# Two-layer latent model on one core: the key norms of the first cross attention as a product with ones, a logarithm and an exponential

### Which function is being tuned?

```python
def rmsnorm(x, gamma, eps=1e-08):
    n = jnp.linalg.norm(x, axis=-1, keepdims=True) * x.shape[-1] ** (-0.5)
    return x / jnp.maximum(n, eps) * gamma
xn = layernorm(x, ln_x_g, ln_x_b)          # context, 64 x 257 x 256
ln = layernorm(latents, ln_l_g, ln_l_b)    # latents, 64 x 32 x 256
q = (ln @ Wq).reshape(b, m, h, d).transpose(0, 2, 1, 3)      # 16 heads of 64
kv = jnp.concatenate([xn @ Wkv, ln @ Wkv], axis=1)
...
qn = rmsnorm(q, qn_g) * scale
kn = rmsnorm(k, kn_g)
sim = jnp.einsum('bhid,bhjd->bhij', qn, kn)
...
attn = jax.nn.softmax(sim.astype(jnp.float32), axis=-1).astype(sim.dtype)
out = jnp.einsum('bhij,bhjd->bhid', attn, v)
```

### What was edited?

The keys' squares are multiplied with a matrix of ones, 64 rows by 32 columns for each head, in 16 products on tiles of the array. Their output has the sum for a key and head on all 32 query rows of that head, in the layout of the scores. ACT takes the logarithm of sum/64 from PSUM and the exponential of -1/2 of it straight into `rkb`, POOL limits it to 1e8. The copies and transposes of the sums, the scaling, the power, the split, the spreading product and the matrices `heads` and `sel` are gone. The third and fourth part of the keys go to other PSUM banks than before, the sums lie in banks 6 and 7, POOL takes the inverse deviations of the context rows first in a step, and the last term of the first half of the mixing product comes after two terms of the second half. Tables of ACT are loaded by hand.

```diff
@@ -163,24 +163,6 @@
         return self.nc.vector.tensor_scalar(out, self.kit.X[:, n, :], self.m.mv[:, n, 0:1], rstd, ALU.subtract, ALU.mult)
 
 
-def thirds(ap):
-
-    halves = ap.rearrange("p t (i x) -> p (t i) x", i=2)
-    return [halves[:, :, 8 * i:8 * i + 8] for i in range(3)]
-
-
-def split3(nc, pool, parts, rest, value, done, count, passed):
-
-    nc.gpsimd.tensor_copy(parts[0], value).then_inc(done, 1)
-
-    pool.wait_ge(done, count + 1)
-    nc.gpsimd.tensor_tensor(rest, value, parts[0], ALU.subtract).then_inc(done, 1)
-    hold(pool, done, count + 2, passed)
-    nc.gpsimd.tensor_copy(parts[1], rest).then_inc(done, 1)
-    pool.wait_ge(done, count + 3)
-    nc.gpsimd.tensor_tensor(parts[2], rest, parts[1], ALU.subtract).then_inc(done, 1)
-
-
 def past(engine, sem, value):
 
     if not isinstance(value, int) or value > 0:
@@ -201,14 +183,15 @@
         self.m = kit.buffers(
             stack, q=([P, self.QB, NP_, S], F32), kT=([P, 2, NP_, NK], F32), mask=([P, 2, NK], BF16), one=([P, P], BF16), tails=([P, 2, D], F32R),
             raw=([P, 2, KF, D], F32), stats=([P, KF, 6], F32), mv=([P, 2, KF, 2], F32), rstd=([P, 2, KF], F32), rows=([P, self.RB, KF, D], F32),
-            x_hi=([P, 2, FC, ROWS], F32R), x_lo=([P, 2, FC, ROWS], F32R), ksq=([P, NP_, ROWS], F32), sums=([P, ROWS], F32), ss=([P, KF * H], F32), rk=([P, KF * H], F32),
-            rest=([P, KF * 2, H // 2], F32), rk3=([P, KF, P], BF16), rkT=([P, ROWS], BF16), rkb=([P, HC, NK], F32))
-        self.s = kit.sems(stage, "set stats aggr eps rstd cent rows rT_ps x_hi x_lo k_ps kT ksq last_k sum_ps sums ssT_ps ss rk rk3 rkT_ps rkT spread_ps rkb score x_add "
+            x_hi=([P, 2, FC, ROWS], F32R), x_lo=([P, 2, FC, ROWS], F32R), ksq=([P, NP_, ROWS], F32), ones=([P, S], F32),
+            lns=([P, HC, ROWS], F32), rkb=([P, HC, NK], F32))
+        self.s = kit.sems(stage, "set stats aggr eps rstd cent rows rT_ps x_hi x_lo k_ps kT ksq last_k sum_ps lns root rkb score x_add "
                           "passed_dve passed_pool")
         self.raw_in, self.stack_in = kit.pair(stage, "raw_in"), kit.pair(stage, "stack_in")
         self.batch_in = kit.several(stage, "batch_in", self.QB)
 
-        self.rows_bank, self.norm_bank, self.key_bank = kit.psum(4), kit.psum(5), [kit.psum(6), kit.psum(7)]
+        self.rows_bank, self.key_bank = kit.psum(4), [kit.psum(i) for i in (6, 7, 6, 5)]
+        self.sum_bank = kit.bank[3]
 
     def raw(self, engine, n, j):
         engine.dma_start(self.m.raw[:, j % 2], self.kit.dram.ctx[n, 0:self.ROWS, :].rearrange("(c p) d -> p c d", p=P)).then_inc(self.raw_in[j % 2], 16)
@@ -230,7 +213,7 @@
 
     kit, nc, m, s, wk = front.kit, front.kit.nc, front.m, front.s, front.weights.mk
     RB, KEYS, ROWS, NK = front.RB, front.KEYS, front.ROWS, front.NK
-    rows_bank, norm_bank, key_bank, raw_in = front.rows_bank, front.norm_bank, front.key_bank, front.raw_in
+    rows_bank, key_bank, raw_in = front.rows_bank, front.key_bank, front.raw_in
 
     def norm_stats(n, k, loads):
 
@@ -268,36 +251,24 @@
         if not isinstance(n, int) or n >= 2:
             dve.wait_ge(s.s_ps, n * HC + (-HC))
         dve.wait_ge(s.k_ps, n * KEYS + (i + 1))
-        nc.vector.tensor_copy(m.kT[:, k, 2 * i:2 * i + 2, 0:ROWS], banks[i % 2].rearrange("p (a r) -> p a r", a=2)).then_inc(s.kT, 1)
-
-    def key_sums(n):
-        dve.wait_ge(s.ssT_ps, n + 1)
-
-        past(dve, s.rk, n)
-        nc.vector.tensor_scalar(m.ss[:].rearrange("p (t m c) -> p t c m", t=KF, c=BT), norm_bank[:, ROWS:2 * ROWS].rearrange("p (t c x) -> p t c x", t=KF, c=BT)[:, :, :, 0:HC],
-                                1.0 / DH, 1e-16, ALU.mult, ALU.max).then_inc(s.ss, 1)
-
-    return named(dict(norm_stats=norm_stats, norm_rows=norm_rows, rows_low=rows_low, keys=keys, key_sums=key_sums))
+        nc.vector.tensor_copy(m.kT[:, k, 2 * i:2 * i + 2, 0:ROWS], banks[i].rearrange("p (a r) -> p a r", a=2)).then_inc(s.kT, 1)
+
+    return named(dict(norm_stats=norm_stats, norm_rows=norm_rows, rows_low=rows_low, keys=keys))
 
 
 def keyed_pool(front, pool):
 
     kit, nc, m, s, wk = front.kit, front.kit.nc, front.m, front.s, front.weights.mk
     RB, KEYS, ROWS, NK = front.RB, front.KEYS, front.ROWS, front.NK
-    rows_bank, norm_bank, key_bank, raw_in = front.rows_bank, front.norm_bank, front.key_bank, front.raw_in
+    rows_bank, key_bank, raw_in = front.rows_bank, front.key_bank, front.raw_in
 
     def rstd(n, k):
         hold(pool, s.aggr, (n + 1) * KF, s.passed_pool)
         inv_root(nc, pool, kit.neg_half[:, 0:KF], m.rstd[:, k, :], m.mv[:, k, :, 1], 1.0, LN_EPS, ALU.add, s.eps, n + 1, s.rstd)
 
-    def key_norms(n):
-        pool.wait_ge(s.ss, n + 1)
-        nc.gpsimd.tensor_tensor(m.rk[:], m.ss[:], kit.neg_half[:, 0:KF * H], ALU.pow).then_inc(s.rk, 1)
-        hold(pool, s.rk, n + 1, s.passed_pool)
-
-        if not isinstance(n, int) or n > 0:
-            hold(pool, s.rkT_ps, n, s.passed_pool)
-        split3(nc, pool, thirds(m.rk3[:]), m.rest[:], m.rk[:].rearrange("p (t h) -> p t h", t=KF * 2), s.rk3, n * 4, s.passed_pool)
+    def limit(n):
+        pool.wait_ge(s.root, n + 1)
+        nc.gpsimd.tensor_scalar(m.rkb[:, :, 0:ROWS], m.rkb[:, :, 0:ROWS], 1e8, None, ALU.min).then_inc(s.rkb, 1)
 
     def last_key(n, k):
 
@@ -305,14 +276,14 @@
             hold(pool, s.s_ps, n * HC + (-HC), s.passed_pool)
         nc.gpsimd.tensor_copy(m.kT[:, k, :, ROWS + S:NK], kit.last_kT[:, :, bass.ds(n, 1)]).then_inc(s.last_k, 1)
 
-    return named(dict(rstd=rstd, key_norms=key_norms, last_key=last_key))
+    return named(dict(rstd=rstd, limit=limit, last_key=last_key))
 
 
 def keyed_scalar(front, act):
 
     kit, nc, m, s, wk = front.kit, front.kit.nc, front.m, front.s, front.weights.mk
     RB, KEYS, ROWS, NK = front.RB, front.KEYS, front.ROWS, front.NK
-    rows_bank, norm_bank, key_bank, raw_in = front.rows_bank, front.norm_bank, front.key_bank, front.raw_in
+    rows_bank, key_bank, raw_in = front.rows_bank, front.key_bank, front.raw_in
 
     def rows_high(n, k):
         act.wait_ge(s.rT_ps, n + 1)
@@ -327,31 +298,26 @@
         past(act, s.sum_ps, n)
         nc.scalar.activation(m.ksq[:, 2 * i:2 * i + 2, :], m.kT[:, k, 2 * i:2 * i + 2, 0:ROWS], ACT.Square).then_inc(s.ksq, 1)
 
-    def key_sums(n):
+    def log(n, banks=front.sum_bank):
+
         act.wait_ge(s.sum_ps, n + 1)
-        past(act, s.ssT_ps, n)
-        nc.scalar.copy(m.sums[:], norm_bank[:, 0:ROWS]).then_inc(s.sums, 1)
-
-    def norms_T(n):
-        act.wait_ge(s.rkT_ps, n + 1)
-        past(act, s.spread_ps, n * 2)
-        nc.scalar.copy(m.rkT[:], norm_bank[:, 0:ROWS]).then_inc(s.rkT, 1)
-
-    def spread(n):
-
+        past(act, s.root, n)
+        nc.scalar.activation(m.lns[:].rearrange("p (r h) x -> p h r x", h=2), banks.rearrange("p h (r x) -> p h r x", r=2), ACT.Ln, scale=1.0 / DH).then_inc(s.lns, 1)
+
+    def root(n):
+
+        act.wait_ge(s.lns, n + 1)
         past(act, s.score, n * HC)
-        for i in range(2):
-            act.wait_ge(s.spread_ps, n * 2 + (i + 1))
-            nc.scalar.copy(m.rkb[:, 2 * i:2 * i + 2, 0:ROWS], key_bank[i].rearrange("p (c r) -> p c r", c=2)).then_inc(s.rkb, 1)
-
-    return named(dict(rows_high=rows_high, key_squares=key_squares, key_sums=key_sums, norms_T=norms_T, spread=spread))
+        nc.scalar.activation(m.rkb[:, :, 0:ROWS], m.lns[:], ACT.Exp, scale=-0.5).then_inc(s.root, 1)
+
+    return named(dict(rows_high=rows_high, key_squares=key_squares, log=log, root=root))
 
 
 def keyed_tensor(front, pe):
 
     kit, nc, m, s, wk = front.kit, front.kit.nc, front.m, front.s, front.weights.mk
     RB, KEYS, ROWS, NK = front.RB, front.KEYS, front.ROWS, front.NK
-    rows_bank, norm_bank, key_bank, raw_in = front.rows_bank, front.norm_bank, front.key_bank, front.raw_in
+    rows_bank, key_bank, raw_in = front.rows_bank, front.key_bank, front.raw_in
 
     def rows_T(n, b):
         pe.wait_ge(s.rows, (n + 1) * KF)
@@ -366,60 +332,35 @@
 
     def keys(n, k, i, banks=key_bank):
         pe.wait_ge(s.x_hi, n + 1)
-        if i >= 2:
-            pe.wait_ge(s.kT, n * KEYS + (i - 1))
-        elif not isinstance(n, int) or n >= 2:
-
-            pe.wait_ge(s.rkb, n * 2 + (i - 3))
-        elif n == 1:
-            pe.wait_ge(s.kT, KEYS + (i - 1))
+        if i == 2:
+            pe.wait_ge(s.kT, n * KEYS + 1)
+        elif i == 0 and n > 1:
+
+            pe.wait_ge(s.lns, n)
         for a in range(2):
             pr = 2 * i + a
             terms = [(w, x, f) for w, x in ((wk.wk_hi, m.x_hi), (wk.wk_lo, m.x_hi), (wk.wk_hi, m.x_lo)) for f in range(FC)]
             for at, (w, x, f) in enumerate(terms):
                 if i == 0 and a == 0 and at == 2 * FC:
                     pe.wait_ge(s.x_lo, n + 1)
-                mm = nc.tensor.matmul(banks[i % 2][:, a * ROWS:(a + 1) * ROWS], w[:, f, pr * P:(pr + 1) * P], x[:, k, f, :],
+                mm = nc.tensor.matmul(banks[i][:, a * ROWS:(a + 1) * ROWS], w[:, f, pr * P:(pr + 1) * P], x[:, k, f, :],
```

(191 more changed lines are left out.)

3 lines of the change are left out of this document (removed).

### What does the profiler show before the change?

The page is one execution under the profiler, slowest core; times in us unless marked ns, Lnnn a source line. Parts: engine busy times, 40 slices in busy tenths (PEclk is TensorE's granted clock), DMA queues, the critical chain, the costliest instruction groups (busy, mean ns, idle before and its releaser), DMA issues. The chain is left out here.

```text
span 2532.3 us, 63976 instructions
## 1 busy us (share of the span) xinstructions
PE 2396.0 (95%) x24375; PEld 1871.1 (74%) x24394; DVE 1717.8 (68%) x4016; ACT 1254.4 (50%) x2934; POOL 1475.8 (58%) x1656
## 2 busy tenths in 40 slices
PE   7999999999999999999777999699999999999998
PEld 3557787878787888887455578588888888887566
DVE  6887868686868686865576844466556656644886
ACT  4656656565656565655342323254454445444333
POOL 6867757676767676765673245575466446322455
PEclk9999999999999999999898999799999999999999
DMA  5341211111111111110103359452234234210001
GB/s 195 142 146 42 64 36 47 36 47 36 46 37 44 39 41 41 42 37 15 31 4 115 129 183 306 155 159 83 68 100 99 68 79 100 63 53 30 3 4 36
DMA packets 225072, 190.01 MB, mean 75 GB/s; under 512 B 89473, under 2 KB 212930, under 8 KB 224770
## 3 DMA queue, kind: packets, MB, share of 16 engines
q1 hardware_dynamic: 211330, 154.45, 20.6%
q0 software_dynamic: 9216, 27.28, 4.6%
q10 hardware_dynamic: 4224, 4.20, 0.5%
HBM read 151.53 MB, written 34.31 MB: 73 GB/s over the span
## 5 line engine op out<-in xcount | busy, mean ns | idle before, releaser
L295 POOL TENSOR_TENSOR rk<-ss,neg_half 128x32 f32<-128x32 f32 x64 | 348.0, 5437 | 247.6 <-DVE ss L277 247.6
L1887 PE MATMUL banks<-rowsT,qk 128*128 128x257 f32 x1024 | 245.3, 382 | 0.6 <-ACT qk L1812 0.6
L328 ACT ACTIVATE ksq<-kT 128x512 f32<-128x512 f32 x256 | 161.1, 629 | 161.2 <-DVE kT L271 161.1
L271 DVE COPY kT<-banks 128x512 f32<-128x512 f32 x256 | 177.0, 692 | 61.0 <-PE banks L382 56.3
L382 PE MATMUL banks<-x_hi,wk_hi 128*128 128x256 f32 x1024 | 213.2, 289 | 1.1 <-DVE kT L271 1.0
L1887 PEld LDWEIGHTS banks<-rowsT,qk 128*128 128x128 f32 x1024 | 190.9, 192 | 27.7 <-ACT qk L1812 0.8
L382 PE MATMUL banks<-x_hi,wk_lo 128*128 128x256 f32 x1024 | 206.4, 283 | 0.0
L382 PE MATMUL banks<-x_lo,wk_hi 128*128 128x256 f32 x1024 | 205.3, 282 | 0.1
L1275 ACT ACTIVATE score<-score,ntop 128x289 f32<-128x289 f32 x256 | 135.4, 530 | 113.1 <-DVE ntop L1139 112.9
L1700 POOL DMA_INDIRECT parts<-scratch_expert,address x128 | 134.2, 1049 | 90.8 <-DVE residual L1593 45.6
L1730 POOL CAST r_hi<-diff 128x512 fp32r<-128x512 f32 x64 | 41.4, 647 | 236.7 <-PE banks L1913 233.8
(11 more groups left out here) (377 smaller groups left out, 6464.1 us busy)
## 6 DMA issues: line engine op xcount, KB each, us to landing
rowsT<-in_ctxT SPq DMA_DIRECT2D x64, 257.0 KB
wgu<-in_expert_gu SPq DMA_DIRECT2D x64, 256.0 KB, 3.8
rows<-in_ctx SPq DMA_DIRECT2D x64, 256.0 KB
raw<-in_ctx SPq DMA_DIRECT2D x61, 256.0 KB
scratch_qT<-qT SPq DMA_DIRECT2D x16, 512.0 KB, 2.6
scratch_kT<-kT SPq DMA_DIRECT2D x16, 512.0 KB, 3.1
q<-scratch_qT SPq DMA_DIRECT2D x64, 128.0 KB
kT<-scratch_kT SPq DMA_DIRECT2D x64, 128.0 KB
```

Source lines behind the costliest of these rows:

```text
L271: nc.vector.tensor_copy(m.kT[:, k, 2 * i:2 * i + 2, 0:ROWS], banks[i % 2].rearrange("p (a r) -> p a r", a=2)).then_inc(s.kT, 1)
L295: nc.gpsimd.tensor_tensor(m.rk[:], m.ss[:], kit.neg_half[:, 0:KF * H], ALU.pow).then_inc(s.rk, 1)
L328: nc.scalar.activation(m.ksq[:, 2 * i:2 * i + 2, :], m.kT[:, k, 2 * i:2 * i + 2, 0:ROWS], ACT.Square).then_inc(s.ksq, 1)
L1887: mm = nc.tensor.matmul(score[h][:, c - h * HALF, 0:CTX], m.qk[:, f, j, c * BT:(c + 1) * BT, :].rearrange("p h q -> p (h q)"), m.rowsT[:, ...
```

### What were the times without the change?

| what | value |
|---|---|
| median of 3 runs | 2532.25 us (2527.24 to 2532.91) |
| span of the profiled execution | 2532.3 us |
| PE busy | 2396.0 us (95%) |
| PEld busy | 1871.1 us (74%) |
| DVE busy | 1717.8 us (68%) |
| ACT busy | 1254.4 us (50%) |
| POOL busy | 1475.8 us (58%) |
| `cross_keyed` | from about 197 us to about 1180 us |
| from one batch's scores to the next, within a group | 14.17 us (737.78 to 751.95) |
| from 400 to 600 us | PE busy 200.00, DVE 147.35, ACT 117.32, POOL 130.94 us; granted clock 1.00 |

### Faster or slower?

| | before | after |
|---|---|---|
| median | 2530.47 us (4 runs, 2527.24 to 2532.91) | 2492.17 us (4 runs, 2490.63 to 2494.5) |
| span of the profiled execution | 2532.3 us | 2490.6 us |
| first mask product of the stage's scores | 197.32 us | 197.54 us |
| the same of batch 63 | 1187.63 us | 1148.71 us |
| a step inside a group | 14.16 to 14.18 us, one of 14.28 | 13.49 to 13.57 us, seven of 13.65 to 13.88 |

The account below looks back on a forecast made before the run. It took TensorE's almost gapless queue to bound the 64-batch stage. 62 x 0.75 = 46 us of steps and 5 us at the front made 51 us less, 2481 us, in a range from 2462 to 2503 us.

Parts of the forecast that it names:

- GpSimd's power of 5.43 us is not the limit: In the 64-batch stage, GpSimd loses a 5.43 us power; its wait for the sums shows it wasn't the limit.
- the new key sums cost as much as the old: In TensorE's queue each batch, 16 products on 64x32 tiles take about 1.0 us, like the old sums: saving about nil.
- A saving of 0.75 us a batch: Net shortening of each batch's step in the 64-batch stage: 0.75 us, counted as 62 x 0.75 = 46 us.
- The two transposes of the sums: Removed from TensorE's queue each batch: 0.34 us less the drain that stays, so about 0.28 us saved.
- idle times of 0.17 and 0.21 us: TensorE's gaps around the spreading product each batch, claimed to go in part.
- The two small bf16 products ahead of the probabilities' transposes: Removed from TensorE's queue each batch (745.17 to 745.24): 0.07 us saved.
- ScalarE's exponential push the last squares and VectorE's remainders back: In each batch, the new exponential delays the last squares, and VectorE's remainders with them, by some 0.2 us.
- A gain of 5 us in the front of the first two batches: Before the stage's steps, a chain of transposes and spreading with the second power behind it: 5 us gained in all.
- the minimum on GpSimd: New cast-like GpSimd instruction in each batch, put at about 1.2 us.
- ScalarE's long passes put the softmax chain last: Rival in each batch: costs 1 us where 0.8 is saved, time near 2545 us; chance of slower 0.04.

### Why was the prediction right, and where its terms were off?

**The main cause.** The first cross attention takes 64 batches in steps that are set by TensorE's queue, and the change takes products out of that queue. The step fell from 14.17 to 13.51 us; over the stage that made 39.1 us of the 41.7 us by which the two profiled spans differ, and the median fell from 2530.47 to 2492.17 us. With products of the old shapes put back on constants, and the logarithm, the exponential and the minimum kept, the step was 14.18 us and the kernel took 2533.05 us, as before the change (ratio 1.0005, interval 0.9988 to 1.0022). That is the whole gain, given back by PE's queue alone. The gain has two parts: 0.28 us a step come from the products alone, and 0.38 us only together with the new order of the mixing product, which is part of the change.

**That GpSimd's power of 5.43 us is not the limit: right.** It was the most striking line of the old profile, 348 us of busy time, and the largest single thing that the change removed. With the power turned into a product of 0.25 us, the old kernel took 2528.42 us (ratio 0.9998, interval 0.9984 to 1.0013) with steps of 14.17 us. The profile had said so: GpSimd waited 197.6 us for the sums ahead of these same instructions between 300 and 1100 us.

**That the new key sums cost as much as the old: right.** Sixteen products on 64x32 tiles held the queue for 1.02 us, the eight old ones for 1.00 us. The price was read from the scores, which have the same tiles: 1.14 us for 289 columns.

**A saving of 0.75 us a batch: too much; it was 0.66.** Three terms were mis-sized. The two transposes of the sums, which stood between the halves of the mixing product, were put at 0.28 us, from load to load; with and without them that product takes 3.13 and 2.92 us, so they cost 0.21 us. And some 0.12 us were added for idle times of 0.17 and 0.21 us around the product that spread the norms over the query rows, on top of the product's own 0.33 us (746.70 to 747.03). But the 0.21 us lies inside those 0.33 us, and the 0.17 us is still there, now ahead of the key sums: it stands where the queue goes from full-size products to small tiles. The two small bf16 products ahead of the probabilities' transposes, put at the 0.07 us from their load to the next, were worth more: the stretch from the scores' end to the end of the key products takes 6.25 us with them behind it and 6.16 without, and it is at 6.25 us again where the products are put back. The ledger is then 0.33 for spreading, 0.07 and 0.09 for the two bf16 products, 0.21 for the transposes, less 0.04 and 0.02 us by which the transposes of the probabilities and the key sums grew: 0.64 of the 0.66 us. The Trainium skill's page TensorEngine Tiling (Array Packing), under Key Properties, says that changing the tiling mode drains TensorE; the trace agrees, with 0.17 us idle where the queue goes to small tiles and 0.41 us where it comes back, in both kernels. Whether the drain alone makes these gaps was not tested.

**The step that was missed: what the removed products had covered.** The prediction took each product's time as saved one for one, let ScalarE's exponential push the last squares and VectorE's remainders back by some 0.2 us, and gave the new order of the mixing product no term. With that order undone and everything else new, the kernel took 2515.44 us and the step was 13.89 us: the removed products alone save 0.28 us of the 0.66. The other 0.38 us come only with the reordering, which by itself, in the old kernel, is worth nothing (2531.0 us, ratio 1.0001). The reason is in the distance between events. The last key product, the copy of the probabilities and the start of the mixing product, before:

```profile
744.82 0.31 PEld L382 LDWEIGHTS banks<-x_lo,wk_hi 128*128 128x128 f32 x2
...
746.70 1.05 ACT L1282 CAST p_hi<-banks 128x512 fp32r<-128x512 f32 x2
...
748.03 0.19 PEld L1377 LDWEIGHTS banks<-p_hi,r_hi 128*128 128x128 f32 x1 [0.41 <-issue]
```

The same after:

```profile
737.39 0.31 PEld L346 LDWEIGHTS banks<-x_lo,wk_hi 128*128 128x128 f32 x2
...
739.28 1.05 ACT L1206 CAST p_hi<-banks 128x512 fp32r<-128x512 f32 x2
...
740.17 0.19 PEld L1299 LDWEIGHTS banks<-p_hi,r_hi 128*128 128x128 f32 x1 [0.41 <-issue]
```

ScalarE begins to copy the probabilities 1.88 us after that key load before and 1.89 us after, so the exponential pushed this chain back by 0.01 us and not by 0.2. But the mixing product begins 3.21 us after the same load before and 2.78 us after, since the spreading product and the bf16 products between them are gone. The copy's lead on it shrinks from 1.33 to 0.89 us. So the last operand of the first half, which VectorE makes at the end of that chain, comes too late for its old place: with the old order the queue stood still there for 0.54 us. Two products of the second half put ahead of it cover nearly all of the wait. The sum came out near the truth because the reordering was part of the change, not because the prediction had seen it.

**A gain of 5 us in the front of the first two batches: none shows.** The stage's first scores came at 197.32 us before and 197.54 after. That moment scatters by more than a microsecond where nothing ahead of it was changed (198.72 us in the old kernel with only the mixing product reordered), but no gain of 5 us hides in that. TensorE came to the end of its earlier work 2.3 us sooner and then waited 2.5 us longer. Its load of the first scores before, and the last minimum and that load after:

```profile
197.32 0.14 PEld L1346 LDWEIGHTS banks<-mask,one 1*128 1x128 bf16 x4 [2.83 <-issue]
```

```profile
193.50 2.79 POOL L271 TENSOR_SCALAR rkb<-rkb 128x1024 f32<-128x1024 f32 x1 [13.19 <-ACT rkb L311]
...
197.54 0.14 PEld L1269 LDWEIGHTS banks<-mask,one 1*128 1x128 bf16 x4 [5.31 <-issue]
```

Before, the end of that front was not the power: with the power made cheap, the first scores came at 197.92 us, with the same 2.83 us of idle time. After, the last thing is the minimum on GpSimd (193.50 to 196.29 us), which the prediction put at 1.2 us and which takes 2.78. With the minimum cut to 128x4 numbers, TensorE's idle time was 3.81 us, 1.5 us less.

**The minimum also costs inside the stage, a little.** With the minimum cut, the usual step stayed at 13.51 us, but the first step was 1.0 us shorter and the steps of 13.65 to 13.88 us went, another 2.2 us in all. With the old order of the mixing product, the long minimum made no such steps; why it does in the new order was not tested. So the gap between the 51 us of the forecast and the 39.1 us of the stage is 62 x 0.09 = 6 us of step, 5 us at the front, and 2 us of longer steps (each rounded; together they come to 1 us more than the gap). The range, 2462 to 2503 us, held the result.

**ScalarE's long passes put the softmax chain last: no.** That was the strongest way to a slower kernel. Each pass took 1.05 us, ScalarE is busy for 51% of the span, and the step is PE's. ScalarE's and VectorE's chain shows in the step only with the old order of the mixing product.

### What carries over to other kernels?

Where one engine's queue sets the step, price a change by what stands in that queue, from load to load, and ignore the busiest-looking line of another engine: 5.43 us of power a batch were worth nothing, 0.66 us a batch out of TensorE's queue, with the new order that this needed, were worth 38 us. But work in that queue is also the cover under which another engine finishes: when taking it out, look which operand was just in time, and move independent work ahead of that operand's use in the same change.

### What did the runs show of the hardware beyond that?

An elementwise instruction on GpSimd cost 2781 ns for 128x1024 fp32 numbers and 231 ns for 128x4, so 2.5 ns an element of a partition; a conversion of 128x512 took 611 ns, 1.2 ns an element. The price of the one is no estimate for the other. ScalarE took 1051 ns for the logarithm of as many numbers from PSUM and 1047 ns for the exponential.

With the long minimum, VectorE's first pass over the rows (two inputs in SBUF) rose from 482 to 676 ns in the mean, with single ones up to 1191 ns. It did not meet the minimum, which was over by then, but GpSimd's subtraction (also two inputs in SBUF), which the minimum had pushed back. One step of the new kernel:

```profile
727.67 1.30 POOL L1159 TENSOR_TENSOR r_lo<-rows,r_hi 128x512 fp32r<-128x512 f32 x1
...
728.42 1.22 DVE L236 SCALAR_TENSOR_TENSOR rows<-raw,mv,g_x 128x256 f32<-128x256 f32 x2
```

The same in the kernel with the short minimum:

```profile
735.30 1.29 POOL L1159 TENSOR_TENSOR r_lo<-rows,r_hi 128x512 fp32r<-128x512 f32 x1
...
738.63 0.88 DVE L236 SCALAR_TENSOR_TENSOR rows<-raw,mv,g_x 128x256 f32<-128x256 f32 x2
```

The pair of passes takes 1.22 us where it overlaps the subtraction and 0.88 us where it doesn't. In the whole trace of the new kernel, 53 of these 128 passes overlap the subtraction and take 932 ns in the mean, the other 75 take 481 ns, and none overlaps a minimum; with the short minimum none overlaps the subtraction. The Trainium skill's page SBUF — State Buffer, under Who interferes with whom, says that a VectorE instruction with two SBUF inputs contends with a GpSimd instruction that reads SBUF; the traces agree, with these 0.34 us. It cost the step nothing here: with the short minimum and passes of 482 ns, the usual step stayed at 13.51 us. So a long instruction can slow another engine without meeting it, by what it pushes back behind itself.
